# Attention scores in 32-row by 64-column matmul tiles, keys masked straight out of PSUM

### What is the reference?

```
q, k, v = split(x @ w_qkv + b_qkv)                 # 12 heads of 16 channels each
A = einsum('bhnd,bhmd->bhnm', q, k)                # 36 x 36 scores per image and head
attention 0:      attn = 1 + A*s + 0.5*(A*s)**2, divided by its row sum
attention 1, 3:   attn = softmax(A * s)
out = einsum('bhnm,bhmd->bhnd', attn, v) @ w_proj + b_proj
```

### What does the change do?

- Scores: the heads' channels are reordered on the host, so that each strip of 32 channels holds two heads of a half. A score matmul takes 32 channels by 2 x 36 = 72 columns; there are 12 per pair of images in place of 4. The first image's matmul takes 64 query columns in place of 36, and so fills the padding rows, which were set by a memset before. Each strip has a PSUM bank (0, 1, 2); the next pair's scores wait until this pair's are read.
- Keys: two masked copies instead of six, each straight from the projection's PSUM, one by ScalarE and one by VectorE, with bias columns masked on the host. KT is no longer written for the keys, GpSimd does none.
- Mixtures: for each group of three heads the two images alternate. Transposes and mixtures share bank 3, so a transpose waits for the read of the mixture before.
- Order: the first scores of a block move ahead of the last mixture of the block before; transposes and mixtures alternate. Six entries (15 dummies) leave IDLE.

```diff
-HHEADS = HEADS // 2
-POOL_FROM = 5
+STRIP = 32
+STRIPS = HALF // STRIP
+SHEADS = STRIP // HEAD
+SCOLS = 2 * SHEADS * SEQ
+TURNED_BANK = STRIPS
...
-        return o + [t[0], then[0], s[2], v[0], e[2], t[1], s[3], v[1], e[3], w[0], then[2], t[2], w[1]] + split + [
-            t[3], w[2], w[3], then[3]]
-    o += [t[0], s[2], v[0], e[2]] + norm + [t[1], s[3]]
+        return o + [t[0], then[0], s[2], v[0], e[2], w[0], s[3], v[1], e[3], t[1], then[2], w[1], t[2]] + split + [
+            then[3], w[2], t[3], w[3]]
+    o += [t[0], s[2], v[0], e[2]] + norm + [w[0], s[3]]
...
+def _joined(first, second):
+    return first[:-1] + [second[0], first[-1]] + second[1:]
...
-    o += _attend(0, 1, (0, 0), [("n", "a", 0)], [("ws", 0, 1)], _front(1, 0))
+    o = _joined(o, _attend(0, 1, (0, 0), [("n", "a", 0)], [("ws", 0, 1)], _front(1, 0)))
...
 IDLE = {
-    ("gate", 0): 2, ("cb", 0): 2, ("cb", 1): 1, ("x", 1, 0): 3, ("x", 1, 1): 3, ("x", 5, 1): 3, ("k", 1, 0): 2,
-    ("k", 1, 1): 2, ("k", 3, 1): 2, ("T", 1, 1, 3): 3, ("W", 1, 1, 3): 3, ("T", 3, 1, 3): 8, ("W", 3, 1, 2): 2,
+    ("gate", 0): 2, ("cb", 0): 2, ("cb", 1): 1, ("T", 1, 1, 3): 3, ("W", 1, 1, 3): 3, ("T", 3, 1, 3): 8, ("W", 3, 1, 2): 2,
...
+        def key_spread(a, b, half, j):
+            g = gbanks(("k", a, b), HALF, BLOCK)[:, half, :].rearrange("p (i m) -> p i m", m=SEQ)
+            return KB[:, half, b * IMAGES // 2:(b + 1) * IMAGES // 2, j, :], g, const_sb[0:HALF, HM_AT + j:HM_AT + j + 1]
...
             def scores(a, b, t):
...
-                if n >= 2:
-                    pe.wait_ge(shifted, n - 1)
-                for s in range(2):
-                    i = 2 * (b * BPAIRS + t) + s
-                    for k in range(2):
-                        last = mm(R[SECOND * s:SECOND * s + SEQ, n % 2, k * HHEADS * SEQ:(k + 1) * HHEADS * SEQ],
-                                  QT[:, k, i * SEQ:(i + 1) * SEQ],
-                                  KB[:, k, i, :, :].rearrange("p h m -> p (h m)"), start=True, stop=True)
+                if n >= 1:
+                    pe.wait_ge(shifted, n)
+                for k in range(2):
+                    for s in range(2):
+                        i = 2 * (b * BPAIRS + t) + s
+                        m = SEQ if s else SECOND
+                        for g in range(STRIPS):
+                            strip = slice(g * STRIP, (g + 1) * STRIP)
+                            last = mm(R[SECOND * s:SECOND * s + m, g, k * SHEADS * SEQ:(k + 1) * SHEADS * SEQ],
+                                      QT[strip, k, i * SEQ:i * SEQ + m],
+                                      KB[strip, k, i, :, :].rearrange("p h m -> p (h m)"), start=True, stop=True)
...
             def transpose_probs(a, b, t):
...
                 if n >= 1:
-                    pe.wait_ge(pt_ready, n)
+                    pe.wait_ge(o_ready, n)
...
             def mix(a, b, t):
...
-                if n >= 1:
-                    pe.wait_ge(o_ready, n)
-                for s in range(2):
-                    for g in range(GROUPS):
-                        last = mm(R[SECOND * s:SECOND * s + SEQ, 3, g * GW:(g + 1) * GW],
-                                  PT[:, n % 2, g, SECOND * s:SECOND * s + SEQ],
+                for g in range(GROUPS):
+                    for s in range(2):
+                        m = SEQ if s else SECOND
+                        last = mm(R[SECOND * s:SECOND * s + m, TURNED_BANK, g * GW:(g + 1) * GW],
+                                  PT[:, n % 2, g, SECOND * s:SECOND * s + m],
                                   V[:, 2 * (b * BPAIRS + t) + s, g, :], start=True, stop=True)
...
             def keys_or_queries(n, a, b):
...
+                if n == "k" and a != 2:
+                    for half in range(2):
+                        if half == 1:
+                            act.wait_ge(kb_dve, 2 * (2 * MHA[a] + b) + 1)
+                        dst, src, mask = key_spread(a, b, half, 0)
+                        bias = 0.0 if a == 3 else col(f"A{a}_bk0", half)
+                        A(dst, src, ACT.Identity, bias=bias, scale=mask).then_inc(kb_act, 1)
+                    return
...
             def spread_keys(a, b):
...
-                for h in range(POOL_FROM):
-                    v.tensor_scalar(KB[:, :, b * IMAGES // 2:(b + 1) * IMAGES // 2, h, :], src,
-                                    const_sb[0:HALF, HM_AT + h:HM_AT + h + 1], None, ALU.mult).then_inc(kb_dve, 1)
+                for half in (1, 0):
+                    if half == 0:
+                        dve.wait_ge(kb_act, 2 * (2 * MHA[a] + b) + 1)
+                    dst, src, mask = key_spread(a, b, half, 1)
+                    if a == 3:
+                        ins = v.tensor_scalar(dst, src, mask, None, ALU.mult)
+                    else:
+                        ins = v.tensor_scalar(dst, src, mask, col(f"A{a}_bk1", half), ALU.mult, ALU.add)
+                    ins.then_inc(kb_dve, 1)
...
-            def spread_keys(a, b):
-                wait_emptied(pool, ("k", a, b))
-                src = KT[:, :, bc(b)].rearrange("p a (i m) -> p a i m", m=SEQ)
-                for h in range(POOL_FROM, HHEADS):
-                    g.tensor_scalar(KB[:, :, b * IMAGES // 2:(b + 1) * IMAGES // 2, h, :], src,
-                                    const_sb[0:HALF, HM_AT + h:HM_AT + h + 1], None, ALU.mult).then_inc(kb_pool, 1)
```

More of the change, by code:

```diff
@@ L42 @@
 KEEP = (DIM, DIM // 2, DIM // 3)
-COLS = ["A0_bq", "A0_bk", "A0_bv", "ln1_g", "ln1_b", "A1_bq", "A1_bk", "A1_bv", "ln2_g", "ln2_b",
+COLS = ["A0_bq", "A0_bk0", "A0_bk1", "A0_bv", "ln1_g", "ln1_b", "A1_bq", "A1_bk0", "A1_bk1", "A1_bv", "ln2_g", "ln2_b",
         "A2_bq", "A2_bk", "n1l_g", "n1l_b", "n1s_g", "n1s_b", "n2l_g", "n2l_b", "n2s_g", "n2s_b"]
@@ L56 @@
 HM_AT = ID_AT + 128
-VM_AT = HM_AT + HHEADS
+VM_AT = HM_AT + SHEADS
 AM_AT = VM_AT + GROUPS * GW
@@ L89, in _attend @@
     if then[-1][0] == "h" and then[0] == ("x", 2, 0):
-        return o + [t[0], then[0], s[2], v[0], e[2], t[1], s[3], v[1], e[3], w[0], then[2], t[2], w[1]] + split + [
-            t[3], w[2], w[3], then[3]]
-    o += [t[0], s[2], v[0], e[2]] + norm + [t[1], s[3]]
+        return o + [t[0], then[0], s[2], v[0], e[2], w[0], s[3], v[1], e[3], t[1], then[2], w[1], t[2]] + split + [
+            then[3], w[2], t[3], w[3]]
+    o += [t[0], s[2], v[0], e[2]] + norm + [w[0], s[3]]
     if then[-1][0] == "h":
-        return o + [w[0], then[0], e[3], t[2], v[1], w[1]] + split + [t[3], ("table", "gelu"), w[2], then[2], w[3], then[3]]
-    return o + [w[0], then[0], e[3], t[2], w[1], v[1]] + _residual_norm(norm) + [then[1], t[3], then[2], w[2]] + split + [then[3], w[3]]
+        return o + [then[0], e[3], t[1], v[1], w[1], t[2]] + split + [then[2], w[2], t[3], ("table", "gelu"), w[3], then[3]]
+    return o + [then[0], e[3], t[1], v[1], w[1]] + _residual_norm(norm) + [then[1], t[2], then[2], w[2]] + split + [then[3], t[3], w[3]]
+def _joined(first, second):
+    return first[:-1] + [second[0], first[-1]] + second[1:]
 def _residual_norm(norm):
@@ L109, in _order @@
     o += _attend(0, 0, (), [], [("ws", 0, 0), ("qs", 1)], [("nop",)] + _front(0, 1)[1:])
-    o += _attend(0, 1, (0, 0), [("n", "a", 0)], [("ws", 0, 1)], _front(1, 0))
-    o += _attend(1, 0, (0, 1), [("n", "a", 1)], [("ws", 1, 0)], _front(1, 1))
+    o = _joined(o, _attend(0, 1, (0, 0), [("n", "a", 0)], [("ws", 0, 1)], _front(1, 0)))
+    o = _joined(o, _attend(1, 0, (0, 1), [("n", "a", 1)], [("ws", 1, 0)], _front(1, 1)))
     h = _hidden("M", 0)
-    o += _attend(1, 1, (1, 0), [], [("ws", 1, 1)], [("x", 2, 0), ("nop",)] + h[0:2])
+    o = _joined(o, _attend(1, 1, (1, 0), [], [("ws", 1, 1)], [("x", 2, 0), ("nop",)] + h[0:2]))
     o += [("O", 1, 1), h[2], ("p", 1, 1), ("x", 2, 1), ("s", "M", 0)]
@@ L140, in _order @@
     h = _hidden("F", 0)
-    o += _attend(3, 1, (3, 0), [("n", "n2", 0)], [], [("x", 6, 0), ("nop",)] + h[0:2])
+    o = _joined(o, _attend(3, 1, (3, 0), [("n", "n2", 0)], [], [("x", 6, 0), ("nop",)] + h[0:2]))
     o += [("O", 3, 1), h[2], ("p", 3, 1), ("n", "n2", 1), ("s", "F", 0), ("x", 6, 1), ("last tile", "F", 0), ("n", "d", 0)]
@@ L178, in _vector_order @@
     move(("h", "M", 0, 0), ("W", 1, 1, 3))
+    move(("h", "M", 0, 1), ("h", "M", 0, 0))
     move(("h", "F", 0, 0), ("W", 3, 1, 3))
@@ L183, in _vector_order @@
             move(("S", a, b, 3), ("W", a, b, 0))
+        move(("S", a, 1, 0), ("W", a, 0, 3))
+    move(("S", 1, 0, 0), ("W", 0, 1, 3))
     move(("S", 1, 0, 3), ("x", 1, 1))
@@ L192, in _scalar_order @@
     o = list(ORDER)
-    h = ("h", "M", 0, 0)
-    o.remove(h)
-    o.insert(o.index(("T", 1, 1, 3)) + 1, h)
+    for i in (1, 0):
+        o.remove(("h", "M", 0, i))
+        o.insert(o.index(("T", 1, 1, 3)) + 1, ("h", "M", 0, i))
+    o.remove(("h", "F", 0, 0))
+    o.insert(o.index(("table", "gelu")) + 1, ("h", "F", 0, 0))
     o.insert(o.index(("T", 1, 1, 2)) + 1, ("table", "gelu"))
@@ L220, in _emptying @@
         return 0 if piece[1:] in SPLIT_X else 1
```

(102 more changed lines are left out.)

### Where does the old version spend its time?

The page is one execution under the profiler, slowest core; times in us unless marked ns, Lnnn a source line. Parts: engine busy times, 40 slices in busy tenths (PEclk is TensorE's granted clock), DMA queues, the critical chain, the costliest instruction groups (busy, mean ns, idle before and its releaser), DMA issues.

```text
span 340.9 us, 6856 instructions
## 1 busy us (share of the span) xinstructions
PE 312.2 (92%) x2804; PEld 279.3 (82%) x2804; DVE 200.2 (59%) x440; ACT 150.0 (44%) x304; POOL 107.6 (32%) x72
## 2 busy tenths in 40 slices
PE   8788999998999999999999999998799888989992
PEld 6685868777698989999899999896687767878992
DVE  2562546787644568397534446366728786354884
ACT  2237546546475354184334443613414653614530
POOL 0091273415431233036953405321601421030011
PEclk9999999999999999999799999999859995999998
DMA  8960020120203002022220201010000000000001
GB/s 250 324 163 0 2 72 3 24 99 2 69 2 121 2 2 70 2 72 69 71 69 3 69 2 28 26 29 26 2 0 2 1 2 0 2 1 2 2 9 42
DMA packets 5822, 14.80 MB, mean 43 GB/s; under 512 B 924, under 2 KB 3072, under 8 KB 5792
## 3 DMA queue, kind: packets, MB, share of 16 engines
q1 hardware_dynamic: 4992, 12.41, 12.8%
q10 hardware_dynamic: 800, 1.97, 1.8%
HBM read 13.49 MB, written 0.88 MB: 42 GB/s over the span
## 4 chain that ended last, share of the span: by engine, by line
PE 65%; DVE 15%; ACT 8%; issue 6%; DMA 3%; POOL 1%; SPq 0%; POOLq 0%; DVEq 0%; ACTq 0%
PE G L537 7%; PE G L539 6%; PE G L538 6%; PE G L621 5%; PE R L537 5%; PE R L538 5%; PE R L539 5%; PE R L648 5%; PE R L684 4%; DVE keys L1169 4%; DMA keys<-in_x 3%; ACT hid_tmp L977 3%; DVE NRM L1102 3%; PE G L526 2%; PE R L526 2%
## 5 line engine op out<-in xcount | busy, mean ns | idle before, releaser
L977 ACT ACTIVATE hid_tmp<-G,hcols_sb 128x288 f32<-128x288 f32 x84 | 37.2, 496 | 68.1 <-PE G L539 66.1
L1449 POOL TENSOR_TENSOR w_parts<-raw_w,w_parts 96x1536 fp32r<-96x1536 f32 (+1 forms) x12 | 38.1, 3178 | 62.7 <-DVE w_parts L1223 62.6
L537 PE MATMUL R<-w_parts,hid_hi 128*96 128x192 f32 x216 | 55.3, 256 | 0.8 <-DVE hid_lo L1217 0.7
L538 PE MATMUL R<-w_parts,hid_hi 128*96 128x192 f32 x216 | 54.9, 254 | 0.0
L539 PE MATMUL R<-w_parts,hid_lo 128*96 128x192 f32 x216 | 54.9, 254 | 0.0
L537 PE MATMUL G<-XT_hi,w_parts 96*128 96x288 f32 (+1 forms) x156 | 48.4, 310 | 1.7 <-ACT hid_tmp L977 1.6
L1217 DVE TENSOR_TENSOR hid_lo<-hid_tmp,hid_hi 128x576 fp32r<-128x576 f32 x33 | 32.5, 992 | 28.2 <-ACT hid_hi L989 28.1
L539 PE MATMUL G<-XT_hi,w_parts 96*128 96x288 f32 (+1 forms) x156 | 46.3, 297 | 0.0
L538 PE MATMUL G<-XT_lo,w_parts 96*128 96x288 f32 (+1 forms) x156 | 46.2, 296 | 0.0
L1443 POOL TENSOR_TENSOR rs<-shifted_var,mhalf 96x3 f32<-96x3 f32 (+3 forms) x13 | 12.7, 976 | 94.4 <-DVE shifted_var L1082 94.4
L537 PEld LDWEIGHTS R<-w_parts,hid_hi 128*96 128x96 f32 x216 | 35.6, 165 | 1.1 <-issue 1.1
(11 more groups left out here) (159 smaller groups left out, 658.8 us busy)
## 6 DMA issues: line engine op xcount, KB each, us to landing
raw_w<-in_ew SPq DMA_DIRECT2D x8, 576.0 KB, 4.3
raw_w<-in_mw SPq DMA_DIRECT2D x2, 576.0 KB, 17.1
raw_w<-in_fw SPq DMA_DIRECT2D x2, 576.0 KB, 4.1
keys<-in_x SPq DMA_DIRECT2D x3, 288.0 KB, 5.5
keys<-in_x SPq DMA_DIRECT2D x1, 864.0 KB, 10.5
qkv_even<-in_qkv SPq DMA_DIRECT2D x2, 432.0 KB, 9.3
brows_sb<-in_brows ACTq DMA_DIRECT2D x1, 675.5 KB, 13.1
values<-in_conv_w ACTq DMA_DIRECT2D x2, 288.0 KB, 4.6
```

The source lines that it names most:

```text
L537: mm(o, w[0], m[0], start=start, stop=False)
L538: mm(o, w[0], m[1], start=False, stop=False)
L977: out_of(turn, A(tmp[:, u, :], gbanks(turn, 128, BLOCK)[:, u, :], ACT.Gelu, bias=hcols_sb[:, bias, 2 * i + u:2 * i + u + 1]))
L1449: g.tensor_tensor(lo, raw[i][:], hi.bitcast(F32), ALU.subtract).then_inc(ws_lo, 1)
```

### What were the times without the change?

| what | us |
|---|---|
| timed runs, median of 3 | 346.18 (343.65 to 347.99) |
| the profiled execution, span | 340.9 |
| TensorE matmul busy | 312.2 (92%) |
| TensorE weight load busy (overlaps matmul) | 279.3 (82%) |
| VectorE busy | 200.2 (59%) |
| ScalarE busy | 150.0 (44%) |
| GpSimd busy | 107.6 (32%) |

### What happened to the run time?

The kernel now needs 12.5% more time.

The changed kernel takes 389.25 us (median of 4 runs, 387.85 to 391.16), beside 345.27 us of the kernel before on the same chip (343.65 to 347.99). The ratio is 1.1255, with a 95% interval of 1.1177 to 1.1333: slower by 12.6%, about 44 us. The profiled execution after has a span of 386.1 us, 45.2 us more than the 340.9 us of before. Executions of one kernel spread by up to 5.5% here (389.60 to 411.19 us in one experiment), the longer ones at a lower granted clock, so ratios with an interval compare the undisturbed ones alone, and where a kernel had too few of them, its times stand without a ratio.

A forecast was written before the change was run, and what follows sets the result against it. TensorE was taken as nearly the limit in the attention blocks, about 1.5 us a block idle. Terms -4.5 (keys), -3 (dummies), -3 (scores), -3.5 (mixtures), +4 (banks), +1 (clock) gave -9 us: 337 us, between 328 and 347.

The forecast's parts named there:

- The single banks give back perhaps 4 us in all: In attention, scores wait for reduce and subtract, 0.6 us each, and transposes for the mixture before: perhaps 4 us lost.
- 1 us of clock: Fewer dummies may cost 1 us through the TensorE clock where it is already 0.91.
- Keys: half of the idle time, 4.5 us.: In attention blocks, fewer masked key copies win half of TensorE's idle time, 0.75 us x 6 = 4.5 us.
- Dummies: 3 us.: Removing 15 dummy matmuls of 0.29 us saves 4.3 us; part returns as idle time, so 3 us counted.
- Scores: 0.72 us a pair, a gain of 3 us: In attention, 24 small score records at 30 ns take 0.72 us a pair, from 0.86: 3 us gained.
- mixtures: a gain of 3.5 us: Attention mixtures alternating between two column tiles drop perhaps from 47 to 38 ns a record: 3.5 us gained.
- The strongest way to the other side: Small score tiles overlap little (+6.5 us), mixtures gain nothing, pieces serialize behind one bank: about 354 us; slower given 0.10.

### Why was the prediction wrong?

The prediction added up to 337 us, 9 us less than before; the change took 389.25 us, 44 more.

**The main cause.** Score tiles of 32 rows write three PSUM banks at once, so transposes and mixtures had to share the fourth, and a pair's transposes now wait until the mixture of the pair before is read; the order that follows puts each mixture right behind the copies it waits for. The kernel before, given this sharing and its order (with 64 rows for the first image's mixture) and keeping its wide score tiles, took 396.25 us beside 344.78 (ratio 1.1526, 1.1264 to 1.1789); the whole change has 1.1255. How much of this the order costs and how much the bank was not separated; by the waits it is mostly the order that the sharing brought, since in that run TensorE waited 23.9 us ahead of mixtures and 1.8 us ahead of transposes. In the change TensorE's waits ahead of mixtures grew from 1.2 to 20.6 us, and around these gaps the clock fell again and again from the higher of its two levels, 2.4 GHz, to the lower, 1.2: the same output projection takes 2.16 us before and 4.13 us after, and the mean granted clock over attention 0 and 1 went from 1.00 to 0.64.

The Trainium skill, page "TensorEngine Tiling (Array Packing)", section "Gotcha 1: PSUM Pressure", says that row tiling raises the pressure on PSUM because different row tiles write to different banks. Here the three strips took three of the four banks, and the sharing of the fourth, with its order, cost 51.5 us (396.25 - 344.78) in the kernel before.

**"The single banks give back perhaps 4 us in all", and "1 us of clock".** The single banks are the one set of score banks, which the next pair's scores get only when this pair's are read, and the one bank of transposes and mixtures. This is the step that failed, by a factor of about ten: both waits and their order, put into the kernel before, took 399.13 us beside 343.52. Four parts were wrong in it. It looked at the score wait, where reduce and subtract are 0.6 us each; put alone into the kernel before, that wait cost 10 to 12 us (356.63 us beside 344.78 by the medians). It named the wait of the transposes in half a sentence and gave it no chain: transpose 0.35 us, copy 0.49 us, mixture 0.60 us, reciprocal and division 0.61 us, and then the next transpose, with ScalarE's copies of the values (1.35 us in which TensorE stands still) in its course. It did not ask what the new order of pieces takes away: before, another pair's transposes and scores stood between the values' transposes and the mixture and filled that time. And it put the clock down as a matter of dummies, while it is a matter of gaps. When 73 dummies were put into the gaps of the changed kernel, it fell from a ratio of 1.1255 to 1.0569, and the clock of attention 0 and 1 rose from 0.64 to 0.96. By these ratios about 24 us of the 44 (0.0686 x 345) come back when the gaps are filled and the clock holds. What makes up the other 20 us was not separated: waiting, dummies that overfill a gap, less what the small tiles save.

The Trainium skill, page "TensorE: Matmul & The Clock Gate", section "A second HAM failure mode: psum-queue depth-cycling", tells of a kernel whose TensorE idles briefly and often between groups of matmuls and whose clock then swings between the two levels. The trace here agrees: TensorE stood idle 20.7 us of the 112.56 us of attention 0 and 1, ahead of mixtures and scores never longer than 2.4 us at a time, and its clock went to and fro (1.00 from 72 to 76 us, 0.50 from 80 to 84).

**"Keys: half of the idle time, 4.5 us."** The prediction counted half of TensorE's idle time as won by fewer key copies. In the kernel before, TensorE's waits put down to key copies are one, of 1.0 us, in the whole span (scores, L648, behind VectorE's copies, L1169; total, times, longest):

```profile
PE R L648 <- DVE keys L1169: 1.0, 1, 1.0
```

The chain of waits ran through the copies for 3 us a block because VectorE was working there, while TensorE had other pieces to do. A line on the chain is not a wait of the bottleneck. The fewer copies were not run alone, so what they gain stays open; TensorE's 1.8 us of waits for VectorE's divisions, which come behind the copies, may hang on them as well.

**"Dummies: 3 us."** The prediction counted 3 us for the 15 dummies that go. Taken out of the kernel before, they changed nothing (ratio 0.9997, 0.9928 to 1.0065). They had stood in time that TensorE spent waiting.

**"Scores: 0.72 us a pair, a gain of 3 us", "mixtures: a gain of 3.5 us."** The direction was right and the first was too small: the scores went from 0.86 to 0.40 us a pair at full clock, 0.46 x 24 = 11 us of TensorE work. Mixtures went from 0.71 to 0.60 us between other matmuls at full clock, 0.11 x 24 = 2.6 us in all; the 0.76 us that the prediction went by was of a mixture with a wait behind it. How much of these gains reached the time isn't shown. The old kernel with both waits but wide tiles and six key copies has a ratio of 1.1647 and the change 1.1255, yet of the 10.1 us between their profiled executions only 4.0 lie in the two attention stages, where the change has the lower clock (0.64 and 0.67 beside 0.76 and 0.73). The gains were bought with the bank.

**The strongest way to the other side** was set at 354 us, for slow small tiles and a serial chain behind one bank; only 6.5 us of slow tiles were worked out in it, the chain was given no sum. The second half of it happened, the first did not, and its price left out the clock.

### What carries over to other kernels?

When a faster form of matmul needs more PSUM banks, price the buffer that it displaces first: write down the chain of the stage that loses it (who must have read before who may write), and ask from the order of pieces what will fill TensorE while that chain runs. Where a bottleneck engine is 95% busy, count idle gaps twice, once as time and once as clock: here TensorE's idle time in the attention stages grew by 26.6 us (16.4 and 10.2), and filling gaps with dummies gave back about 24 us through the clock of the work around them. Where a chain of waits runs through another engine, ask first how long the bottleneck itself waits there: of 3 us a block on the chain it was 1.0 us in the whole span here.

### What did the runs show of the hardware?

- Twelve fp32 matmuls of 32 channels by 72 columns, over three strips of rows and two of columns, take 0.40 us, 33 ns each; four of 96 channels by 216 columns take 0.86 us. Both are at full clock, between other matmuls.
- Adding 73 dummy matmuls made a kernel 6% faster (ratios to the kernel before 1.1255 without and 1.0569 with them), with the mean granted clock over attention 0 and 1 back from 0.64 to 0.96.
